# How an expert layer walks its planned tiles and closes its block: tiles checked in nested groups of four

## What was changed

The block of `finish` is opened with `no_gpsimd_drain=True`. The loop over pairs of tiles with a check for each becomes a loop over groups of four, in which the check of each further tile stands inside the branch of the tile before it. GpSimd's three loads of the last counts move ahead of the walk.

```diff
         def planned_tiles(eng, step):
-
-
-            def step_if_used(i, par):
-                if known(i) and i < FIXED + E - 1:
-                    step(i, par)
-                else:
-                    with eng.If(entry(eng, i, 3, 1) > 0):
-                        step(i, par)
+            last = FIXED + MT
+            group = 4
+
+            def from_tile(i, parity, left):
+
+                with eng.If(entry(eng, i, 3, 1) > 0):
+                    step(i, parity)
+                    if left > 1:
+                        from_tile(i + 1, 1 - parity, left - 1)
             eng.wait_ge(plan, PLANNED)
-            last = FIXED + MT
-            step_if_used(FIXED, FIXED % 2)
-            with eng.Fori(0, (last - FIXED - 1) // 2) as pair:
-                step_if_used(2 * pair + FIXED + 1, (FIXED + 1) % 2)
-                step_if_used(2 * pair + FIXED + 2, FIXED % 2)
-            for i in range(FIXED + 1 + (last - FIXED - 1) // 2 * 2, last):
-                step_if_used(i, i % 2)
+            step(FIXED, FIXED % 2)
+            with eng.Fori(0, (last - FIXED - 1) // group) as several:
+                from_tile(group * several + FIXED + 1, (FIXED + 1) % 2, group)
+            rest = (last - FIXED - 1) % group
+            if rest:
+                from_tile(last - rest, (last - rest) % 2, rest)
...
-        block = ctx.enter_context(nc.Block())
+        block = ctx.enter_context(nc.Block(no_gpsimd_drain=True))
...
                 gather_out(i + 1, 1 - par)
-            planned_tiles(pool, step)
             used = pool.value_load(tiles[0:1, 4, 0:1], min_val=E - 1, max_val=MT)
             every_scatter = [pool.value_load(tiles[0:1, 9 + p, 0:1], min_val=16, max_val=16 * MT) for p in range(2)]
+            planned_tiles(pool, step)
             pool.wait_ge(idx_loaded, used * 16 + 16 * 3)
```

## The computation

```python
def _L0_ffn_ref(x, gate_w, expert_w):        # x: 32 x 32 x 1024, expert_w: 8 x 1024 x 1024
    logits = jnp.einsum('bsh,he->bse', x, gate_w)
    topv, topi = jax.lax.top_k(logits, 2)
    w = jax.nn.softmax(topv, axis=-1)
    onehot = jax.nn.one_hot(topi, 8, dtype=x.dtype)
    w_e = jnp.einsum('bske,bsk->bse', onehot, w)
    return jnp.einsum('bsh,eho,bse->bso', x, expert_w, w_e)
...
x = x + _L0_xattn_ref(_layernorm(x), ctx_4096, ctx_4096, Wq, Wk, Wv, Wo)
x = x + _L0_attn_ref(_layernorm(x), eta)
x = x + _L0_ffn_ref(_layernorm(x), gate_w, expert_w)
```

## Baseline

| what | us |
|---|---|
| median of three runs | 1135.96 (1134.29 to 1136.12) |
| the profiled execution's own time | 1133.16 |
| its span in the profile | 1131.5 |
| TensorE busy | 1057.2 (93% of the span) |
| GpSimd busy | 269.2 (24%) |
| TensorE's part in the chain that ended last | 16% of the span |

### Profiler output for the unedited kernel

How to read it: one execution, slowest core, us unless ns; L and a number is a source line. 1 busy time by engine, 2 the same in 40 slices (tenths; PEclk the granted TensorE clock), 3 DMA queues, 4 the chain that set the end, 5 groups by cost and what they waited for, 6 DMA issues and landing times. The chain is left out here.

```text
span 1131.5 us, 25873 instructions
## 1 busy us (share of the span) xinstructions
PE 1057.2 (93%) x8958; PEld 966.1 (85%) x8959; DVE 663.1 (59%) x1672; ACT 449.7 (40%) x1087; POOL 269.2 (24%) x452
## 2 busy tenths in 40 slices
PE   5799989999999999999999998699998899998993
PEld 5799889999999999999999997577766687877882
DVE  6442246666666666676666666478878355555520
ACT  2221235555555555555555555323324043333300
POOL 2000112111111111111211110044453334334432
PEclk9899999999999999999999998699999899999997
DMA  9144376756656556575665646435556667676321
GB/s 330 40 155 160 98 211 181 207 156 184 195 164 205 163 177 205 159 199 165 181 206 158 196 132 225 123 146 112 95 137 221 246 251 252 221 271 242 98 74 53
DMA packets 82744, 197.84 MB, mean 175 GB/s; under 512 B 18608, under 2 KB 29232, under 8 KB 78544
## 3 DMA queue, kind: packets, MB, share of 16 engines
q1 hardware_dynamic: 64672, 154.15, 43.9%
q0 software_dynamic: 17968, 42.29, 11.8%
HBM read 159.69 MB, written 44.56 MB: 181 GB/s over the span
## 5 line engine op out<-in xcount | busy, mean ns | idle before, releaser
L451 ACT ACTIVATE prob<-bank,nmax 128x257 f32<-128x257 f32 x256 | 122.2, 477 | 242.9 <-DVE nmax L591 242.7
L591 DVE TENSOR_REDUCE nmax<-bank 128x1 f32<-128x257 f32 x256 | 108.8, 425 | 158.2 <-PE bank L784 158.2
L671 PE MATMUL bank<-cT_h,wkv_h 128*128 128x256 f32 x512 | 155.0, 303 | 0.0
L680 PE MATMUL bank<-wkv_h,cT_h 128*128 128x256 f32 x512 | 154.4, 302 | 0.0
L671 PE MATMUL bank<-cT_h,wkv_l 128*128 128x256 f32 x512 | 145.0, 283 | 0.0
L671 PE MATMUL bank<-cT_l,wkv_h 128*128 128x256 f32 x512 | 144.7, 283 | 0.0
L680 PE MATMUL bank<-wkv_h,cT_l 128*128 128x256 f32 x512 | 144.5, 282 | 0.0
L680 PE MATMUL bank<-wkv_l,cT_h 128*128 128x256 f32 x512 | 143.9, 281 | 0.0
L344 POOL DMA_DIRECT2D qcat<-q_scratch x128 | 70.3, 555 | 270.7 <-PE bank L784 267.8
L706 PE MATMUL bank<-ident,prob 128*128 128x128 f32 x512 | 101.3, 280 | 10.5 <-DVE pT L244 7.3
L1668 PE MATMUL bank<-w_h,rows_h 128*128 x272 | 108.7, 400 | 0.0
(11 more groups left out here) (212 smaller groups left out, 2432.2 us busy)
## 6 DMA issues: line engine op xcount, KB each, us to landing
kcat<-k_scratch SPq DMA_DIRECT2D x128, 258.0 KB, 4.2
cx<-in_context SPq DMA_DIRECT2D x32, 1024.0 KB, 7.0
raw<-in_expert_w SPq DMA_DIRECT2D x48, 512.0 KB, 6.5
qcat<-q_scratch POOLq DMA_DIRECT2D x128, 128.0 KB, 3.1
k_scratch<-kT_h SPq DMA_DIRECT2D x32, 258.0 KB, 2.7
k_scratch<-kT_l SPq DMA_DIRECT2D x32, 258.0 KB, 2.9
x_in<-in_x SPq DMA_DIRECT2D x16, 512.0 KB, 6.7
expert_raw<-in_expert_w SPq DMA_DIRECT2D x16, 512.0 KB, 9.7
```

What stands on the lines that cost most here:

```text
L451: act.activation(prob[:, 1 - par, s, 0:SK], s_ps[s % 2][:, 0:SK], ACT.Exp, bias=nmax[:, 1 - par, s:s + 1], accum_out=sums[:, 1 - par, s:s ...
L591: dve.reduce_max(nmax[:, 1 - par, s:s + 1], s_ps[s % 2][:, 0:SK], AXX, negate=True).then_inc(max_done, 1)
L671: o = pe.matmul(k_ps[:, j * 256:(j + 1) * 256], wkv[w][:, k, j * P:(j + 1) * P], cT[t][:, b % 2, k, :], start=(j == 0 and k == 0 and n == ...
L680: o = pe.matmul(v_ps[:, a * KV:(a + 1) * KV], cT[t][:, b % 2, k, a * P:(a + 1) * P], wkv[w][:, k, KV:2 * KV], start=(a == 0 and k == 0 and ...
```

## Measured

Faster: a run takes 1.2% less time than it did.

The kernel after took 1123.09 us (median of six runs, 1120.30 to 1129.62), the kernel before 1137.38 us (median of six, 1134.29 to 1142.39). The ratio is 0.9882, with a 95% interval of 0.9858 to 0.9907: about 13.4 us (0.0118 x 1137.38) faster; the two medians by themselves are 14.3 us apart. Single executions of one kernel differ by several microseconds because TensorE finishes its last product earlier or later: in the eight traces of this document it ends at 1111.7 to 1121.2 us, and the last gather of acc ends 4.2 us behind it each time.

A forecast was written before the change was run, and what follows sets the result against it. TensorE was taken to bound the walk from about 900 us, GpSimd's control the tail. Checks 3.6, loads 2.5 and drain 1 us summed to 7 us, taken as 6.5 us: 1129.5 us, range 1124.5 to 1134 us.

The forecast's parts named there:

- Where: Tail after GpSimd's last gather of acc, 14.4 us to the span's end: all three parts of the change act there.
- The drain has no row; I put 1 us on it.: Close of the block in GpSimd's tail: leaving out the drain was put at 1 us of gain.
- Checks and loads: GpSimd's tail: three checks fewer save 3.6 us (1.2 us each), three loads moved ahead 2.5 us (0.85 us each).
- The walk: Planned tiles: four loop turns fewer save GpSimd 0.7 us each, mostly hidden behind TensorE; moved loads cost 2.5 us; both counted zero.
- The way to lose: Doubled loop body and delayed first gather: 5 us more waiting and a dearer skip, 1139 us; slower by over 0.2% 0.07.

## Afterwards

### Why the prediction missed: the drain was guessed at an eighth of its length

**The main cause.** The kernel is 13.4 us faster because its end is control on GpSimd alone, and the largest piece of that was the drain with which the block closed. Before, the drain took 8.07 us, with all other engines done; with the drain alone left out the kernel took 1128.77 us against 1137.30 us (ratio 0.9926, 0.9898 to 0.9954). The rest came from fewer checks of unused tiles and from the three loads moved ahead: with the drain put back into the kernel after, so that only these two act, it took 1132.20 us against the same 1137.30 us (ratio 0.9945, 0.9915 to 0.9974).

**Where: right.** The prediction put the whole gain into the 14.4 us between GpSimd's last gather and the end of the span, in which nearly nothing computes. Of the 12.7 us by which the profiled span became shorter, 11.6 us lie there: that stretch is 2.8 us after the change.

**The step that failed: "The drain has no row; I put 1 us on it."** The forecast was a sum of three terms in the tail, 3.6 us for three checks, 2.5 us for three loads and 1 us for the drain; rounded down to 6.5 us, it was taken off the median of 1135.96 us. The drain has a row in the trace of before. The views of work and the chain of waits leave out control instructions, or end before them; the view of the one line at which the block closes shows the drain of GpSimd with 8067 ns, those of ScalarE and VectorE with 14 and 17 ns. The term was 7.1 us short. The chain gave a hint: it ended at 1117.1 us, while the span went on to 1131.5 us, and the four checks and three loads that remained behind it fill 4.8 + 2.5 = 7.3 of these 14.4 us by the prediction's own prices (1.2 us for a check, 0.85 us for a load). The 7.1 us that were left had a name to be looked for, and I set a small number in place of that search.

The Trainium skill says in "VectorE: DVE Perf Modes", section "The DRAIN you can't avoid", that the drains of the runtime's boilerplate are about 12 ns on all five engines. The drains here close a block of the program itself. ScalarE's and VectorE's before are near that figure, with 14 and 17 ns; TensorE's, with 74 ns before and 1509 ns after, and GpSimd's, with 8067 ns, are not, so it is no price for them. The Trainium skill's "Perfetto Trace Analysis", section "Sequencer-only Instruction (DRAIN, etc)", says that the reported start of such an instruction lies behind its wait for semaphores. The trace agrees: in the kernel after, GpSimd stands at its waits from 1116.9 us, and the instruction that waits for the scatters is reported with 43 ns from 1118.2 us. By that rule the 8.07 us of the drain hold no wait for semaphores; they were the same when GpSimd came to the drain 2.3 us instead of 6.1 us behind its last gather.

**Checks and loads: 6.1 us by the sum, 3.5 to 3.9 us measured.** This term was 2.2 to 2.6 us too large, for two reasons. The first is the prices: one check costs about 1.0 us, not 1.2 us, and three loads 1.9 to 2.0 us, not 2.5 us. The 0.5 us of issue that the prediction put around a load stand in its row ahead of several register operations of the walk, and the three loads themselves start 0.56 and 0.88 us apart. In the tail, the groups of four alone saved 3.2 us and the moved loads alone 1.6 us, 4.8 us in sum, which is 1.3 us under the forecast. The second is a limit that the sum left out: the last transfers have to land. Both together, with the drain in place, saved 3.9 us, 0.9 us less than the two alone. In the kernel after, GpSimd is through its control at 1116.9 us and its closing branch begins at 1118.4 us, just when the last gather of acc, issued at 1114.91 us with 3.5 us to landing, is done. Earlier arrival buys nothing more there. By luck this error hid part of the drain's 7.1 us; without it the forecast would have been further off. The two errors together make the tail's gain 11.6 us where 7 us were summed; the rest of the difference between 13.4 us and the 6.5 us forecast is no larger than what the walk varies by.

**The walk: no effect seen, as forecast.** Four turns of the loop fewer were to save GpSimd time that is hidden behind TensorE. TensorE's waits for gathered rows in the walk are 10.2 us after and 10.3 us before, and the last gather of acc ends 1.1 us earlier. That is less than what executions of equal walks differ by: with the same walk in groups of four, that gather ended at 1116.0, 1117.0 and 1125.4 us in three traces, so the 1.1 us isn't put down to anything.

**The way to lose: not seen.** The larger loop body and the loads at the start of the walk were to cost up to 5 us of waiting; neither TensorE's waits (10.2 against 10.3 us) nor the tail shows such a cost, and groups and loads with the drain kept were faster than before (1132.20 against 1137.30 us).

### What to carry to other kernels

Where the span goes on behind the last visible instruction, list the control instructions at the closing line of the program (drains, checks, register loads) engine by engine, and price each piece of that stretch from its own row until the stretch is filled. A GpSimd that has issued transfers can be dear to drain: if the program has already waited for all of them on semaphores, as here, the block can close without; at the end of the first block of this same kernel a drain of 4.3 us costs nothing, since GpSimd comes to it at 687.6 us and the engines meet only at 719.9 us. When control in a tail is cut, the gain ends where the last transfer lands.

### What the runs showed of the hardware that was not expected

GpSimd's drain is not of a fixed length, and at the end of the second block it is not a wait that ends with the last transfers. At the end of the second block it took 8.07 us in five traces, whether GpSimd arrived 2.3, 2.9, 4.5 or 6.1 us behind its last gather. A second drain right behind the first took 0.05 us. With a drain ahead of the walk, that one took 5.91 us (of which 1.2 us passed while a gather that GpSimd had just issued still ran) and the one at the end 7.00 us. In the first block of the kernel before, with 160 transfers issued by GpSimd, none of them indirect, it took 4.30 us (4.26 to 4.47 us in the eight traces):

```profile
L156 POOLq DRAIN  x1: 4304/4304/4304, 687.6 to 687.6; - x1
```

The number of transfers since the last drain can't be the measure, as 160 took 4.30 us and 117 took 8.07 us. The number of indirect ones orders the four cases: 0, 28, 51 and 79 of them go with 4.30, 5.91, 7.00 and 8.07 us. That they are the reason is only an order of four values, and no run changed the kind of the transfers. The runs don't tell either whether a drain finishes work that the transfers left behind or sets up something of its own anew after them; what it spends its time on stays open.
